# Squares of the row norms in two blocks of four tiles, and the first transpose of an incoming graph one slot later

### What is the reference?

```python
def _adapt_conv(h, edge_weight, W, b, is_last):          # L1, three times
    h = h @ W + b
    norm = jnp.linalg.norm(h, axis=-1, keepdims=True)
    nh = h / jnp.maximum(norm, EPS)
    cos = jnp.einsum('bij,bkj->bik', nh, nh)
    ew = edge_weight * cos
    h = jnp.einsum('bpq,bqc->bpc', ew, h)
    return h if is_last else jax.nn.relu(h)

def _L0_gnn_ref(e, adj, cost, W, b):                     # L0
    s = jnp.einsum('bid,bij->bjd', e, cost) / adj.sum(-1)[:, :, None]
    return jax.nn.relu(jnp.einsum('bnk,dk->bnd', jnp.concatenate([e, s], -1), W) + b)

h = jnp.maximum(_layernorm(x), 0.0)
x = x + _L0_gnn_ref(h, adj, adj, L0_W, L0_b)
h = jnp.maximum(_layernorm(x), 0.0)
x = x + three_convs(h, adj)                              # _adapt_conv with W0, W1, W2
```

### What does the change do?

The eight squares of a convolution were one step, `sq`. Now four tiles are squared in `sq` and four in `sq2`, one tick further on and never in the same slot unless the phase's limit `last` forces it; `guard` moves to the slot of `sq2` or later, `root` and `nrm` one tick on. For graphs from 2 on, the transposes of the normalised input, `E_hT`, go from 6 to 8 ticks after the start of the entry, `E_take` from 8 to 10, the product `E_e` from 10 to 11, and the addition `E_bias` from 11 to 12 (ticks are rounded up to whole slots). For graphs 2, 4 and 6, whose entry lies in phase (2,b) of the pair before, `E_hT` then has the same slot as `tr` of phase (3,a), and in one slot `tr` goes first, by the order of `PRODUCTS`. Its `E_e` and `E_bias` then have the same slot, too.

```diff
-        self.put("E_hT", g, self.later(s, 6))
+        self.put("E_hT", g, self.later(s, 8 if g > 1 else 6))
...
-        self.put("E_take", g, self.later(s, 8))
-        self.put("E_e", g, self.later(s, 10))
-        self.put("E_bias", g, self.later(s, 11))
+        self.put("E_take", g, self.later(s, 10 if g > 1 else 8))
+        self.put("E_e", g, self.later(s, 11 if g > 1 else 10))
+        self.put("E_bias", g, self.later(s, 12 if g > 1 else 11))
...
         self.put("sq", (f, g), self.later(s, 4), last)
-        self.put("guard", (f, g), self.later(s, 5), last)
-        self.put("root", (f, g), self.later(s, 6), last)
-        self.put("nrm", (f, g), self.later(s, 6), last)
+        self.put("sq2", (f, g), max(self.later(s, 5), self.later(s, 4) + 1), last)
+        self.put("guard", (f, g), max(self.later(s, 6), self.later(s, 4) + 1), last)
+        self.put("root", (f, g), self.later(s, 7), last)
+        self.put("nrm", (f, g), self.later(s, 7), last)
...
+        blocks_of_squares = [(f, g, h) for _, h, f, g in sorted(
+            (slot, h, *key) for (name, key), slot in plan.at.items()
+            for h, step in enumerate(["sq", "sq2"]) if name == step)]
...
-                    dve.wait_ge(sq_done, 2 * plan.nth("sq", (f, g)) + 2)
+                    dve.wait_ge(sq_done, blocks_of_squares.index((f, g, 1)) + 1)
...
-                for f, g in plan.due("sq", s):
-                    i, n = norm_of(f, g)
-                    if n > 0:
-                        act.wait_ge(var_done[2 + i], n)
-                    act.wait_ge(stage_read[1], made(f, g))
-                    for h, ts, _ in HALVES:
-                        done = 2 * plan.nth("sq", (f, g)) + h
+                for h, step in enumerate(["sq", "sq2"]):
+                    for f, g in plan.due(step, s):
+                        i, n = norm_of(f, g)
+                        if n > 0:
+                            act.wait_ge(var_done[2 + i], n)
+                        act.wait_ge(stage_read[1], made(f, g))
+                        done = blocks_of_squares.index((f, g, h))
                         if done > 0:
                             act.wait_ge(sq_done, done)
-                        for t in range(NT)[ts]:
+                        for t in range(NT)[HALVES[h][1]]:
```

### Where does the old version spend its time?

One profiled execution on the slowest core, in us unless ns is written; L12 is line 12 of the kernel. 1 busy time (PEld: TensorE's weight loads), 2 busy tenths in 40 slices (PEclk: granted clock), 3 DMA queues, 4 the chain that ended last, 5 costly groups with the idle time before them and its releaser, 6 DMA issues.

```text
span 818.3 us, 11770 instructions
## 1 busy us (share of the span) xinstructions
PE 757.8 (93%) x3712; PEld 621.7 (76%) x3712; DVE 569.5 (70%) x1284; ACT 509.6 (62%) x1273; POOL 578.6 (71%) x452
## 2 busy tenths in 40 slices
PE   4958789999999899999899999999999989999997
PEld 3746668887778688888687788887777868888885
DVE  5846546768879566586968775686887956666664
ACT  6743546676785456577777564567678456565562
POOL 1207389883838588997464979988383958889986
PEclk9979999999999899999999999999999999999999
DMA  8971200004533260001633441000543410000001
GB/s 339 349 294 33 97 0 1 1 2 157 203 129 123 83 232 1 1 0 53 218 142 121 163 160 72 1 1 1 195 166 130 155 52 26 1 1 2 1 1 52
DMA packets 34254, 76.91 MB, mean 94 GB/s; under 512 B 1296, under 2 KB 17680, under 8 KB 34192
## 3 DMA queue, kind: packets, MB, share of 16 engines
q1 hardware_dynamic: 34192, 76.16, 26.3%
HBM read 71.96 MB, written 4.19 MB: 93 GB/s over the span
## 4 chain that ended last, share of the span: by engine, by line
PE 69%; DVE 13%; ACT 9%; issue 5%; POOL 3%; DMA 0%; POOLq 0%; ACTq 0%; DVEq 0%
PE gram L370 24%; PE ysum L392 22%; PE ysum L401 11%; PE stage L417 7%; PE stage L419 5%; DVE ew L475 3%; ACT mov_hi L638 2%; POOL mov_lo L760 2%; ACT squares L722 2%; ACT val L656 2%; DVE pair L508 2%; DVE stage L553 2%; DVE bn L492 1%; ACT h_sb L656 1%; DVE mov_lo L484 1%
## 5 line engine op out<-in xcount | busy, mean ns | idle before, releaser
L760 POOL TENSOR_TENSOR mov_lo<-ew,mov_hi 128x512 fp32r<-128x512 f32 x384 | 489.7, 1310 | 184.1 <-ACT mov_hi L638 153.2
L475 DVE SCALAR_TENSOR_TENSOR ew<-gram,rnorm,adjt_sb 128x512 f32<-128x512 f32 x384 | 267.9, 743 | 133.5 <-PE gram L370 117.3
L638 ACT ACTIVATE mov_hi<-ew 128x512 fp32r<-128x512 f32 x384 | 224.7, 629 | 177.7 <-DVE ew L475 122.3
L392 PE MATMUL ysum<-mov_hi,sta_hi 128*128 128x512 f32 x512 | 175.0, 413 | 11.4 <-POOL sta_lo L772 6.5
L392 PE MATMUL ysum<-mov_hi,sta_lo 128*128 128x512 f32 x512 | 165.4, 394 | 0.0
L401 PE MATMUL ysum<-mov_lo,sta_hi 128*128 128x512 f32 x512 | 160.0, 395 | 2.0 <-DVE mov_lo L484 1.3
L370 PE MATMUL gram<-ht_lo,ht_hi 128*128 128x512 f32 x384 | 127.3, 393 | 0.0
L370 PE MATMUL gram<-ht_hi,ht_lo 128*128 128x512 f32 x384 | 124.4, 395 | 1.8 <-DVE ew L475 1.7
L370 PE MATMUL gram<-ht_hi 128*128 128x512 f32 x384 | 123.0, 391 | 0.0
L392 PEld LDWEIGHTS ysum<-mov_hi,sta_hi 128*128 128x128 f32 x512 | 91.6, 191 | 36.0 <-issue 23.8
L401 PEld LDWEIGHTS ysum<-mov_lo,sta_hi 128*128 128x128 f32 x512 | 96.1, 189 | 28.8 <-POOL mov_lo L760 4.6
(11 more groups left out here) (43 smaller groups left out, 645.1 us busy)
## 6 DMA issues: line engine op xcount, KB each, us to landing
adj_sb<-in_adj SPq DMA_DIRECT2D x32, 1024.0 KB, 5.2
adjt_sb<-in_adj_t SPq DMA_DIRECT2D x32, 1024.0 KB, 5.0
x_sb<-in_x SPq DMA_DIRECT2D x8, 512.0 KB, 6.2
out<-x_sb SPq DMA_DIRECT2D x8, 512.0 KB, 3.2
cst<-in_consts SPq DMA_DIRECT2D x1, 640.0 KB, 5.1
```

Source lines behind the costliest of these rows:

```text
L392: mm = nc.tensor.matmul(ysum[:, part], sta[:, q * P:(q + 1) * P], mov_hi[:, s % RING_HI, part], start=(q == 0 and sta is hi), stop=False)
L475: nc.vector.scalar_tensor_tensor(out=ew[:, c % RING_EW, cols], in0=gram[:, c % 2, cols], scalar=rnorm[plan.cos_index[f, g] % 4][:, q:q + 1 ...
L638: nc.scalar.activation(mov_hi[:, s % RING_HI, cols], ew[:, c % RING_EW, cols], ACT.Copy)\
L760: nc.gpsimd.tensor_tensor(mov_lo[:, s % RING_LO, cols], ew[:, c % RING_EW, cols], mov_hi[:, s % RING_HI, cols].bitcast(F32), ALU.subtract)\
```

### How long did it take before?

| | |
|---|---|
| Time before | 821.84 us, median of 2 runs (816.86 to 826.81) |
| The profiled execution | 820.13 us |
| Its span in the profile | 818.3 us |
| TensorE matmul, busy | 757.8 us (93%) |
| VectorE / ScalarE / GpSimd, busy | 569.5 / 509.6 / 578.6 us |
| TensorE's share of the chain that ended last | 69% |
| `squares` on ScalarE (line 722) | 192 tiles, 56.8 us busy, and 36.5 us more for reading the accumulator, partly overlapped |
| Mean granted TensorE clock | 0.98 |

### Faster or slower?

The edit cost 1.6% of the run time.

The changed kernel takes 831.1 us (median of 11 runs, 827.54 to 835.43), beside 821.15 us for the kernel before (median of 10 runs). The ratio is 1.0165, with a 95% interval of 1.0124 to 1.0206: slower, while whether by more than 2% stays open. Its profiled execution took 827.54 us with a span of 825.6 us, 7.3 us longer than the 818.3 us of before.

The account below looks back on a forecast made before the run. The prediction took TensorE to bound the kernel. Gains of 8.5 us against 7.5 us of idling and about 2 us for the clock made it 1 us slower than 821.8; it predicted 823 us, range 813 to 832.

Parts of the forecast that it names:

- 2.5 us three times: Entries of graphs 2, 4 and 6: TensorE idles before E_hT until ht_lo has read tr, 7.5 us in all.
- the gain of 8.5 us: Sum of TensorE waits expected to go, at neighbour-sum copies, odd entries and tr; given as about 8 to 9 us.
- 3.6 us at the copy of the neighbour sum: Ends of three neighbour-sum phases: with half the squares behind the copy, TensorE's waits of 1.2 to 1.3 us go.
- 3.5 us at the entries of graphs 3, 5 and 7: Transposes of incoming rows, one slot later, no longer wait 1.2 us each for VectorE to finish with the stage buffer.
- 0.5 us a pair: At tr, which waited for E_take: some 0.5 us a pair goes.
- The cost of the shared slot: tr then E_hT in one slot, graphs 2, 4, 6: 7.5 us idle plus about 2 us for the clock.
- about 2 us for the clock: Clock drop after E_hT's waits: about 2 us in the sum; if it happens, 3 to 7 us in all.

### Why the forecast of no change was wrong

**The main cause is that `E_hT` was put into the slot of `tr`.** `tr` transposes the input of a third convolution, `E_hT` the normalised rows of an incoming graph. Both write the one `stage` buffer, and `tr` goes first. It is read only after the next tile's `ew` and `mov_hi` have passed VectorE and ScalarE, so TensorE stood idle 2.50 us in each of three pairs. Moving those entries one slot further, and nothing else, brought the changed kernel from 825.50 to 815.16 us on one chip; putting those entries back where they were left 815.59 us beside 815.71 us for the kernel before. The forecast had this step, with 2.5 us three times, and it was met to the tenth.

**The step of the forecast that failed is the gain of 8.5 us that was to pay for this.** It was added up from 3.6 us at the copy of the neighbour sum, 3.5 us at the entries of graphs 3, 5 and 7, and 0.5 us a pair where `tr` had waited for `E_take`, with nothing for the later norm steps (`root` on ScalarE and `nrm` on VectorE, which turn the sums of squares into row norms). The changed kernel with the entries of graphs 2, 4 and 6 one slot further has everything but the shared slot. It took 815.16 us beside 811.28 us for the kernel before on the same chip, 3.9 us slower and not 8.5 us faster. The cost of the shared slot, 9.5 us in the forecast, measured 10.3 us there (825.50 less 815.16). So the forecast of no change failed on the side of the gains by some 12 us, and on the side of the cost by about 1 us. The following paragraphs go through the terms. The smallest, 0.5 us a pair, came as 0.4 us, but by luck: the stretch that holds it is as short with the squares split alone, where `E_take` was not moved (68.3 us over the three pairs, where it was 69.5).

**The price of that idle time was put slightly too low.** 7.5 us of waiting and about 2 us for the clock were forecast. From `H`, the product that opens one third convolution, to that of the other, the changed kernel took 79.5 us over the three pairs in its profiled execution, against 68.3 us with those entries one slot further: 11.2 us. Besides the waits, the transposes after them took 1.25 us or more, where the same ones took 1.03 to 1.18 us in the kernels without that wait, and in the second pair the clock fell. The windows of the changed kernel after each of the three waits show it (stretch, length, busy time of TensorE, weight load, VectorE, ScalarE and GpSimd, then the granted clock, the share of the DMA engines and GB/s):

```profile
174.00:179.00 5.00, 4.60 (x24) 3.80 (x25) 1.48 (x3) 2.29 (x11) 4.06 (x4) 1.00 0.00 0
370.00:375.00 5.00, 4.39 (x16) 3.70 (x17) 1.15 (x2) 2.67 (x11) 2.64 (x3) 0.66 0.00 0
566.00:571.00 5.00, 4.30 (x22) 3.55 (x23) 1.49 (x3) 2.59 (x11) 4.06 (x5) 1.00 0.00 0
```

The granted clock was 0.66 once, a mix of 1.2 and 2.4 GHz, and full the other two times, after the same wait of 2.50 us. That pair took 27.5 us instead of 26.0, so the clock cost about 1.5 us here.

**The copy that empties the neighbour sum was sized right.** With half the squares behind it, TensorE no longer waits 1.2 to 1.3 us for it: 3.6 us were forecast, and the three stretches that end there went from 65.5 to 61.5 us, 4.0 us less.

**The gain for the entries of graphs 3, 5 and 7 did not come.** The forecast was that their transposes, one slot later, would find the stage buffer free and save 3.5 us. The wait did go, but the stretch that holds it, from `B_z`, the first product of a finished neighbour sum, to `B_H`, the one behind the second layer norm, became longer, 68.8 us over three pairs against 67.1 us. Two rows of TensorE in that stretch of the changed kernel show new waits:

```profile
222.77 0.73 PE L377 MATMUL gram<-ht_hi,ht_lo 128*128 128x512 f32 x2 [0.25 <-DVE ew L482]
...
229.25 0.63 PE L426 MATMUL stage<-cst,val 128*128 128x128 f32 x4 [0.91 <-ACT val L663]
```

Both end on work that has passed VectorE's queue: the next tile's `ew`, and the second layer norm. With the later entry alone the stretch was 64.6 us, 2.5 us less than before; with the split squares, it was 68.8 us whether the odd entries were moved or not. So the split takes back all that the odd entries give, and 1.7 us more. The rows of VectorE show why. In the changed kernel, where `B_z` starts at 210.11 us, nrm of the third convolution (from `rec` on) now stands between the work on the neighbour sum and the next `ew`:

```profile
216.29 0.20 DVE L513 RECIPROCAL rec<-pair 128x8 f32<-128x8 f32 x1
...
217.46 1.38 DVE L482 SCALAR_TENSOR_TENSOR ew<-gram,rnorm,adjt_sb 128x512 f32<-128x512 f32 x2
218.75 0.86 DVE L499 BATCH_NORM_STATS2 bn<-x_sb 128x6 f32<-128x128 f32 x4
...
225.07 0.75 DVE L526 SCALAR_TENSOR_TENSOR nbias<-mean,rstd 128x8 f32<-128x8 f32 x1
```

With the later entry alone, where `B_z` starts at 213.31 us, nothing stands there:

```profile
219.62 1.40 DVE L475 SCALAR_TENSOR_TENSOR ew<-gram,rnorm,adjt_sb 128x512 f32<-128x512 f32 x2
220.93 0.87 DVE L492 BATCH_NORM_STATS2 bn<-x_sb 128x6 f32<-128x128 f32 x4
...
227.02 0.71 DVE L519 SCALAR_TENSOR_TENSOR nbias<-mean,rstd 128x8 f32<-128x8 f32 x1
```

Counted from `B_z`, the statistics (`bn`) of the second layer norm start at 8.6 us instead of 7.6, and its last step on VectorE, `nbias`, ends at 15.7 us instead of 14.4. The stretch ends 7.1 us after that step in both, so it is 1.3 us longer with the split. A wait that goes ahead of that step only returns as a later one. With root and nrm alone in their old slots, nrm came ahead of the work on the neighbour sum, but VectorE waited 0.72 us there for ScalarE's root and came to that work at 4.7 us instead of 3.0; `nbias` ended at 16.0 us, and the three stretches took 69.4 us.

**What the later norm steps cost in the other layer norm was left out of the sum.** In the stretch from `B_z` to `B_H` of the other graph of a pair, b+2, nrm now stands ahead of `ew` and the second layer norm in VectorE's queue, and VectorE waits there for ScalarE:

```profile
254.68 0.20 DVE L513 RECIPROCAL rec<-pair 128x8 f32<-128x8 f32 x1 [3.17 <-ACT pair L656]
...
258.68 2.17 DVE L560 SCALAR_TENSOR_TENSOR stage<-stage,rdeg,x_sb 128x128 f32<-128x128 f32 x8
```

That stretch took 25.3 us in the second pair of the changed kernel and 26.9 us in the other two. TensorE waited equally long for `val` in all three (1.3 and 0.9 us), but the clock fell behind these waits in the first and the third, as the windows there show (in the same order as above):

```profile
272.50:277.50 5.00, 3.62 (x15) 2.93 (x16) 1.21 (x2) 4.90 (x11) 3.50 (x3) 0.78 0.64 210
470.50:475.50 5.00, 3.93 (x21) 3.25 (x22) 0.91 (x2) 4.60 (x11) 3.50 (x4) 1.00 0.67 215
665.00:670.00 5.00, 3.53 (x15) 2.82 (x16) 1.31 (x2) 5.00 (x12) 3.49 (x3) 0.78 0.58 210
```

At the full clock, then, it took 25.3 us; without the split it took 23.5 us (the later entry alone, all three pairs), and with root and nrm alone in their old slots 23.6 us in the one pair that was free of the event of the last section. The split therefore costs about 1.8 us a pair there, which eats the 1.3 us a pair that it saves at the copy. The split alone gave no gain: 815.44 us beside 815.71 us, ratio 0.9991 (0.9956 to 1.0027).

The profiled execution of before happened to hold two of those events, in stretches of 28.8 and 28.2 us where the pair without one took 23.5 us, which made the difference of the two profiled spans smaller (7.3 us) than that of the medians on the chip where the changed kernel took 825.50 us and the kernel before 811.28 us (14.2 us). That the runs of before on that chip were free of them is inferred, since they left no trace. The stretches agree with it. With the entries one slot further, A, B, C and D took 68.3, 61.5, 68.7 and 77.6 us over three pairs; before, they took 69.5, 65.5, 67.1 and, at 23.5 us each for D, 70.5 us. That is 3.5 us more, and 3.9 us was measured.

### What carries over to other kernels?

When two products share one buffer, look at who reads the first one and where that read stands in its engine's program: a slot apart, the read hides behind large matmuls, while in the same slot TensorE waits for everything ahead of the read in two other queues. A wait that disappears is worth something only if no later product waits longer for the same queue; compare the length of the whole stretch and not the wait. Splitting a burst also delays what comes after its last piece, so the steps behind it have to be followed to their place in every queue.

### What was not expected of the hardware?

One short step of VectorE, a `SCALAR_TENSOR_TENSOR` on 128x8 elements with two inputs in SBUF, took between 167 ns and 4.38 us in the kernel before. The row of it and that of GpSimd at the same time, in the kernel before, and the same pair of rows one pair of graphs later:

```profile
264.64 4.38 DVE L508 SCALAR_TENSOR_TENSOR pair<-rec,var 128x8 f32<-128x8 f32 x1
```

```profile
256.45 12.54 POOL L760 TENSOR_TENSOR mov_lo<-ew,mov_hi 128x512 fp32r<-128x512 f32 x10
```

```profile
460.74 0.63 DVE L508 SCALAR_TENSOR_TENSOR pair<-rec,var 128x8 f32<-128x8 f32 x1
```

```profile
452.56 12.54 POOL L760 TENSOR_TENSOR mov_lo<-ew,mov_hi 128x512 fp32r<-128x512 f32 x10
```

In the first case the step ended at 269.02 us, 0.03 us after GpSimd's run of ten tiles had ended (256.45 + 12.54 = 268.99). In the second it ended in the middle of such a run. When it was held, TensorE waited 3.1 us for `val`, and the matmuls after that ran at the lower clock (0.50 granted from 272 to 277 us). The same happened once more in the kernel before (4.36 us), twice with root and nrm in their old slots (4.38 us each), and once ahead of an entry with the later entry alone (4.63 us); each time the step ended 0.02 to 0.03 us after GpSimd's run. What decides between the two was not tried.

The Trainium skill, on its page SBUF — State Buffer, section "Who interferes with whom", states that a VectorE instruction with two SBUF inputs contends with a GpSimd instruction that reads SBUF. The same page of the Trainium skill, section "SBUF: two separate sides", states that whichever of the two starts first gets the shared ports for its whole instruction while the other blocks. The rows agree that the step waits for GpSimd; one tile of GpSimd took 1.25 us here (12.54 / 10), though, and the step waited across more than three of them.
